# A Mamba-style mixer and a four-expert feed-forward on eight cores: PSUM banks and slot order of the first expert layer, the order table, and the final norms

### What is the reference?

```python
x = x + _layernorm(mixer(_layernorm(x)))          # in-projection, conv, silu, softplus gate, out-projection
# second layer on t = _layernorm(x), E = 4 experts, H = 1024, I = 4096
expert_idx = jnp.argmax(t @ W_router, axis=-1)
h = _gelu(einsum('th,ehi->tei', t, W1) + b1)      # only the chosen expert's row of h is used
y = h_chosen @ Wo + bo + t
y = _layer_norm(y, ln_gamma, ln_beta)             # first final norm
x = x + _layernorm(y)                             # second final norm, then the residual
```

### What does the change do?

- First expert layer: slots lie in seven banks (0 to 5 and 7), so only slots 7 to 10 share a bank. Even passes go over the slots in the order 4, 5, 6, 0, 7, 1, 8, 2, 9, 3, 10, and odd passes in the order 0 to 10. The waits for the GELUs follow from that.
- The order table `idxc` is made from the gather table by 19 single-column matmuls, eleven ScalarE copies of one row, and 16 small matmuls, in passes 4 to 14. The one-hot operands that VectorE built after each even pass are gone.
- The add of `bo` for `lb_tok` moves to the out-projection loop, straight from the normed tile (the reload from HBM is gone). VectorE does only weight copies in the passes.
- Router: the transposes of tiles 12 to 15 go to banks 4 and 5, the rank also waits for the previous position, and the inverse comes after rank and logits.
- Final norms: sums come from accumulators of the evacuation and of the second affine step, the sums of squares from a ScalarE Square with an accumulator, instead of `bn_stats` on VectorE. The residual add of every tile is on VectorE.

```diff
--- before
+++ after
...
@@ -251,18 +250,29 @@
         c = 1024 * chunk0(s)
         return T["xsT"][:, c:c + 8 * width(s)].rearrange("p (k j) -> p k j", j=width(s))
 
+
+    turns = ((4, 5, 6, 0, 7, 1, 8, 2, 9, 3, 10), tuple(range(NWIN)))
+
     def ps_slot(s):
 
-        c = 256 * (s // 6)
-        return PS[s % 6][:, c:c + width(s)]
+        c = 256 * (s // 7)
+        return PS[(0, 1, 2, 3, 4, 5, 7)[s % 7]][:, c:c + width(s)]
+
+    def ps_first(s):
+
+        return PS[s % 6][:, 0:width(s)]
 
     def f1_at(g, s):
 
-        return NWIN * (g - 1) + s + 1
+        return NWIN * (g - 1) + turns[g % 2].index(s) + 1
 
     def wc_at(g, s):
 
-        return NWIN * (g - 2) + s + 1
+        return NWIN * (g - 2) + turns[g % 2].index(s) + 1
+
+    def tp_bank(i):
+
+        return PB[6] if i < 12 else PB[4 + i % 2]
 
     def dt_buf(u):
 
...
@@ -311,6 +320,9 @@
                         s.dma_start(out=T[dst][:], in_=dr[src][:]).then_inc(S["cst2"], 16)
             for t in range(5):
                 sp_reload(s, t)
+            s.wait_ge(S["pz_ve"], 32)
+            s.wait_ge(S["xc_act"], 32)
+            s.dma_start(out=T["bo"][:], in_=dr["bgb_t"][0]).then_inc(S["bo"], 16)
             for t in range(NT):
                 n = 17 + t
                 s.wait_ge(S["x2_pl"], t + 1)
@@ -319,25 +331,17 @@
                 s.dma_start(out=ln2_tok[128 * t:128 * (t + 1), :], in_=ln2[t % 3][:]).then_inc(SL[t % 3], 16)
                 if 1 <= t <= NT - 5:
                     sp_reload(s, t + 4)
+                if t >= 1:
+                    sp_lb(s, t - 1)
+            sp_lb(s, NT - 1)
             s.wait_ge(S["sp_pe"], 64)
             s.dma_start(out=T["beta"][:], in_=dr["bgb_t"][2]).then_inc(S["beta"], 16)
-            s.wait_ge(S["op_pe"], NT)
-            s.dma_start(out=T["bo"][:], in_=dr["bgb_t"][0]).then_inc(S["bo"], 16)
-            for i in range(3):
-                s.wait_ge(SL[i], 16 * ((NT - 1 - i) // 3 + 1))
-            s.wait_ge(S["xt_pe"], NCH)
-            for t in range(2):
-                sp_lb_load(s, t)
-            for t in range(NT):
-                s.wait_ge(S["lb_ve"], t + 1)
-                s.dma_start(out=lb_tok[128 * t:128 * (t + 1), :], in_=T[f"lbo{t % 2}"][:]).then_inc(LS[t % 2], 16)
-                if t + 2 < NT:
-                    sp_lb_load(s, t + 2)
             s.wait_ge(S["f1_pe"], f1_at(63, 10))
             s.dma_start(out=T["gamma"][:], in_=dr["bgb_t"][1]).then_inc(S["gamma"], 16)
 
-        def sp_lb_load(s, t):
-            s.dma_start(out=T[f"lbi{t % 2}"][:], in_=ln2_tok[128 * t:128 * (t + 1), :]).then_inc(LL[t % 2], 16)
+        def sp_lb(s, t):
+            s.wait_ge(S["lb_ve"], t + 1)
+            s.dma_start(out=lb_tok[128 * t:128 * (t + 1), :], in_=T[f"lbo{t % 2}"][:]).then_inc(LS[t % 2], 16)
 
         def sp_reload(s, t):
             n = 17 + t
...
@@ -472,14 +476,7 @@
                     init_y(g, f + 5)
                 if f >= 2 and f - 2 < NT:
                     t = f - 2
-                    if t < NT - 2:
-                        g.wait_ge(GG[t % 5], 16 * (t // 5 + 1))
-                        g.wait_ge(S["nrm2_act"], t + 1)
-                        g.tensor_tensor(Y[t % 8][:], Y[t % 8][:], T[f"x2g{t % 5}"][:], ALU.add
-                                        ).then_inc(S["res_pl"], 1)
-                        g.wait_ge(S["res_pl"], t + 1)
-                    else:
-                        g.wait_ge(S["res_ve"], t - (NT - 2) + 1)
+                    g.wait_ge(S["res_ve"], t + 1)
                     g.indirect_dma_start(out=y_out, out_offset=bass.IndirectOffsetOnAxis(
                         ap=T["idxc"][:, t:t + 1], axis=0), in_=Y[t % 8][:], in_offset=None).then_inc(YS[t % 8], 16)
             for i in range(8):
@@ -537,12 +534,12 @@
                 if it == 0:
                     pe_xp(t, 30)
                     pe_xp(t, 31)
-                if 0 <= it - 5:
-                    pe_inverse(t, it - 5)
                 if 0 <= it - 4 < NT:
                     pe_rank(t, it - 4)
                 if 0 <= it - 3 < NT:
                     pe_logits(t, it - 3)
+                if 0 <= it - 5:
+                    pe_inverse(t, it - 5)
                 if it < NT:
                     pe_outproj(t, it, 1)
                 if 0 <= it - 2 < NT:
@@ -560,17 +557,20 @@
                     pe_win_transpose(t, s + 1)
                 pe_first_row(t, s, ereg)
             for g in range(2, 64):
-                if g >= 6 and g % 2 == 0 and g // 2 - 3 < NT:
-                    pe_order(t, g // 2 - 3)
-                for s in range(NWIN):
+                if g % 2 == 0 and 4 <= g <= 14:
+                    pe_order(t, g // 2 - 2)
+                for s in turns[g % 2]:
                     pe_expert(t, g, s)
             for c in range(16):
                 half, q = divmod(c, 8)
                 i, n = wq_of(c)
                 t.wait_ge(WQ[i], n)
                 for j in range(8):
-                    if c == 0 and j < 6:
-                        t.wait_ge(S["g_act"], NWIN * 31 + min(j + 6, 10) + 1)
+                    if c == 0 and j == 6:
+                        t.wait_ge(S["ord_ve"], 1)
+                    elif c == 0:
+                        s = min(j, 6)
+                        t.wait_ge(S["g_act"], NWIN * 31 + (s + 8 if s < 4 else s + 1))
                     elif half == 1 and q == 0:
                         t.wait_ge(S["ev_ve"], j + 1)
                     for k in range(4):
@@ -695,12 +695,16 @@
             t.wait_ge(S["ln2_act"], i + 1)
             if i == 0:
                 t.wait_ge(S["sp_act"], 24)
-            if i >= 1:
+            if i == 12:
+                t.wait_ge(S["sp_act"], 64)
+            if 1 <= i < 12:
                 t.wait_ge(S["oh_ve"], i)
-            if i >= 2:
+            if 2 <= i < 12:
                 t.wait_ge(S["pos_ve"], i - 1)
+            if i >= 14:
+                t.wait_ge(S["lt_act"], i - 1)
             for k in range(8):
-                ins = t.transpose(PB[6][:, 128 * k:128 * (k + 1)], ln2[i % 3][:, 128 * k:128 * (k + 1)], T["id_bf"][:])
+                ins = t.transpose(tp_bank(i)[:, 128 * k:128 * (k + 1)], ln2[i % 3][:, 128 * k:128 * (k + 1)], T["id_bf"][:])
             ins.then_inc(S["tp_pe"], 1)
 
         def pe_logits(t, i):
@@ -714,7 +718,10 @@
 
         def pe_rank(t, i):
             t.wait_ge(S["oh_ve"], i + 1)
-            t.wait_ge(S["lt_act"], min(i + 2, NT))
+            if i >= 1:
+                t.wait_ge(S["pos_ve"], i)
+            if i + 1 < 12:
+                t.wait_ge(S["lt_act"], i + 2)
             t.matmul(PS[6][:, 16:20], T["up_bf"][:], oh[:, i, :], start=True, stop=False, skip_group_check=True)
             if i == NT - 1:
                 t.wait_ge(S["n_act"], NT - 1)
@@ -729,12 +736,20 @@
             t.matmul(PS[7][:, 128:256], T["rowh"][:], T["colh"][:], start=(i == 0), stop=(i == NT - 1),
                      skip_group_check=True).then_inc(S["inv_pe"], 1)
 
-        def pe_order(t, i):
-
-
-            t.wait_ge(S["cx_ve"], i + 1)
-            t.matmul(PS[6][:, 0:32], T["colh"][:], T["rowh"][:, 0:32], start=(i == 0), stop=(i == NT - 1),
-                     skip_group_check=True).then_inc(S["cx_pe"], 1)
+        def pe_order(t, r):
+
+            if r >= 1:
+                t.wait_ge(S["or_act"], r)
+            if r < 5:
+                for c in range(4 * r, min(4 * r + 4, NCH)):
+                    j = 128 * (c - 4 * r)
+                    ins = t.matmul(PS[6][0:1, j:j + 128], T["sel"][:, c:c + 1], T["inv"][:], start=True, stop=True)
+                ins.then_inc(S["or_pe"], 1)
+            else:
+                for i in range(NT):
+                    ins = t.matmul(PS[6][:, i:i + 1], T["row"][0:1, 128 * i:128 * (i + 1)], T["negh"][0:1, 0:1],
+                                   start=True, stop=True)
+                ins.then_inc(S["oc_pe"], 1)
 
         def pe_win_transpose(t, s):
             for c in range(chunk0(s), chunk0(s) + width(s) // 128):
@@ -756,7 +771,7 @@
                 t.wait_ge(S["g_act"], s - 5)
             v = t.snap(ereg[s], min_val=0, max_val=1536)
             for k in range(8):
-                ins = t.matmul(ps_slot(s), wq[k // 4][:, bass.ds(v + 128 * (k % 4), 128)], xs_slot(s)[:, k, :],
+                ins = t.matmul(ps_first(s), wq[k // 4][:, bass.ds(v + 128 * (k % 4), 128)], xs_slot(s)[:, k, :],
                                start=(k == 0), stop=(k == 7), skip_group_check=True)
             ins.then_inc(S["f1_pe"], 1)
 
@@ -764,13 +779,15 @@
 
             m, kh = divmod(g, 2)
             t.wait_ge(S["wc_ve"], wc_at(g, s))
-            if kh == 0 and s < 6:
-                t.wait_ge(S["g_act"], NWIN * (m - 1) + min(s + 6, 10) + 1)
-            if kh == 1 and s >= 6:
-                t.wait_ge(S["g_act"], NWIN * m + s - 5)
+            if g == 2 and s == turns[0][0]:
+                t.wait_ge(S["g_act"], NWIN)
+            if g > 2 and kh == 0 and s < 7:
```

(155 more changed lines are left out.)

### What does the profiler show before the change?

The page is one execution under the profiler, slowest core; times in us unless marked ns, Lnnn a source line. Parts: engine busy times, 40 slices in busy tenths (PEclk is TensorE's granted clock), DMA queues, the critical chain, the costliest instruction groups (busy, mean ns, idle before and its releaser), DMA issues.

```text
span 1082.0 us, 18443 instructions; the slowest of 8 cores (1063.9 to 1082.0 us)
## 1 busy us (share of the span) xinstructions
PE 943.6 (87%) x6370; PEld 541.6 (50%) x6370; DVE 694.2 (64%) x1749; ACT 481.5 (45%) x899; POOL 296.1 (27%) x415
## 2 busy tenths in 40 slices
PE   2799998999999999427789889889889999999980
PEld 1444443334344454316677777777676444444430
DVE  4688777576847887745577777666563020396995
ACT  4465444677778874401344554454454000031322
POOL 4232211111035545333101010011013211247772
PEclk9899999999999999758999999999999999999995
DMA  9777557567244444333898999756658977976542
GB/s 226 168 125 126 76 78 104 81 94 100 33 92 125 135 147 156 127 97 104 154 196 175 181 190 186 135 101 102 115 99 123 237 108 116 168 182 215 184 165 97
DMA packets 56546, 146.71 MB, mean 136 GB/s; under 512 B 6435, under 2 KB 14883, under 8 KB 56454
## 3 DMA queue, kind: packets, MB, share of 16 engines
q0 software_dynamic: 41472, 101.83, 53.8%
q1 hardware_dynamic: 14982, 43.70, 12.3%
HBM read 187.82 MB, written 29.36 MB: 201 GB/s over the span
## 4 chain that ended last, share of the span: by engine, by line
PE 66%; DVE 11%; ACT 8%; issue 6%; DMA 4%; POOL 3%; another core or an unknown queue 1%; ACTq 1%; DVEq 0%; SPq 0%; POOLq 0%
PE ps L624 20%; PE ps L772 19%; PE ps L579 10%; PE ps L686 9%; ACT h L1294 6%; DVE Y L942 2%; DMA x2g<-x_tok,idxc 2%; PE ps L677 1%; PE ps L663 1%; DVE Y L948 1%; DVE fst L922 1%; DVE fst L923 1%; DMA x<-x_loc 1%; DVE acc L974 1%
## 5 line engine op out<-in xcount | busy, mean ns | idle before, releaser
L772 PE MATMUL ps<-xsT,wc 128*128 128x256 bf16 (+1 forms) x2728 | 282.2, 258 | 34.5 <-ACT h L1294 27.8
L772 PEld LDWEIGHTS ps<-xsT,wc 128*128 128x128 bf16 x2728 | 228.7, 98 | 87.2 <-DVE wc L1085 51.9
L1085 DVE COPY wc<-wq 128x512 bf16 x682 | 188.9, 296 | 101.6 <-PE ps L772 53.9
L1294 ACT ACTIVATE h<-ps,b1w 128x256 f32 (+1 forms) x352 | 156.9, 446 | 200.9 <-PE ps L772 143.7
L624 PE MATMUL ps<-lnT,win 128*128 128x512 bf16 (+1 forms) x1152 | 235.3, 360 | 5.4 <-issue 3.7
L624 PEld LDWEIGHTS ps<-lnT,win 128*128 128x128 bf16 x1152 | 101.5, 98 | 135.9 <-issue 24.6
L974 DVE SCALAR_TENSOR_TENSOR acc<-xs,conv_w,acc 128x512 f32<-128x512 bf16 x192 | 129.8, 745 | 0.0
L489 POOL DMA_DIRECT2D wq<-w_t x64 | 34.0, 532 | 306.1 <-DVE wc L1085 265.3
L686 PE MATMUL ps<-wout,y 128*128 128x512 bf16 x512 | 115.9, 379 | 0.0
L579 PE MATMUL ps<-wq,h 128*128 128x512 bf16 x512 | 110.7, 379 | 0.9 <-ACT h L1294 0.9
L1240 ACT ACTIVATE fsc<-fsc,eps 128x1 f32<-128x1 f32 x32 | 9.3, 290 | 195.4 <-DVE fsc L924 127.8
(11 more groups left out here) (173 smaller groups left out, 1033.6 us busy)
## 6 DMA issues: line engine op xcount, KB each, us to landing
wq<-w_t POOLq DMA_DIRECT2D x64, 512.0 KB, 7.1
x<-x_loc SPq DMA_DIRECT2D x32, 512.0 KB, 5.6
win<-w_in_t POOLq DMA_DIRECT2D x64, 256.0 KB, 4.5
x_tok<-x SPq DMA_DIRECT2D x16, 512.0 KB, 4.7
lb_tok<-lbo SPq DMA_DIRECT2D x16, 512.0 KB, 7.8
wq<-wo_t POOLq DMA_DIRECT2D x16, 512.0 KB, 7.0
h<-wo_t POOLq DMA_DIRECT2D x7, 1024.0 KB, 12.9
wout<-w_out_t POOLq DMA_DIRECT2D x8, 512.0 KB, 8.2
```

Source lines behind the costliest of these rows:

```text
L772: ins = t.matmul(ps_slot(s), wc[:, 512 * s + 128 * k:512 * s + 128 * (k + 1)], xs_slot(s)[:, 4 * kh + k, :], start=(kh == 0 and k == 0 and ...
L1085: v.tensor_copy(wc[:, 512 * s:512 * (s + 1)], wq[g % 3][:, bass.ds(r, 512)]).then_inc(S["wc_ve"], 1)
L1294: s.activation(h[:, bass.ds(v + hrow(m), width(w))], ps_slot(w), AF.Gelu, bias=T["b1w"][:, 32 * w + m:32 * w + m + 1]).then_inc(S["g_act"], 1)
```

### What were the times without the change?

| | before |
|---|---|
| time, median of 3 runs | 1079.62 us (1078.58 to 1081.88) |
| profiled execution's own time | 1083.81 us |
| span of its slowest core (core 5) | 1082.0 us |
| PE / DVE / ACT / POOL busy | 943.6 / 694.2 / 481.5 / 296.1 us |
| matmuls of the first expert layer (L772), busy / idle before | 282.2 / 34.5 us, of which 27.8 for the GELU (L1294) |
| weight copies on VectorE (L1085) | 188.9 us, 682 copies |
| GELUs (L1294) | 156.9 us, 352 |

### Did it help?

The kernel now needs 2.9% less time.

| | before | after |
|---|---|---|
| time, median | 1079.22 us (1078.58 to 1081.88, 4 runs) | 1051.71 us (1047.49 to 1051.98, 4 runs) |
| ratio after / before | | 0.9714, 95% interval 0.9687 to 0.9742: faster |
| profiled execution, span of the slowest core | 1082.0 us (core 5) | 1049.9 us (core 3) |
| first-layer matmuls, busy / idle before | 282.2 / 34.5 us | 272.9 / 7.4 us |

The quotient of the two medians is 0.9745; the ratio in the table, with its interval, is the record's own estimate.

The account below looks back on a forecast made before the run. TensorE, delayed by GELU waits, was taken to set the first expert layer's time. Rows -39, tail -6 and +2 (out-projection 5, router's end -3) sum to -43 us: 1037 us, 8 in 10 between 1026 and 1051.

Parts of the forecast that it names:

- The row: First expert layer: an unhindered row takes about 8.5 us, plus about 0.3 us of waiting at slot 0: 8.8 us.
- All the rows: First expert layer: 31 rows, each 1.25 us shorter, save 39 us, all on the path.
- the router's end: End of the router: the transposes wait less, which takes back 3 us.
- The extra work in the out-projection: Out-projection loop: the adds for lb_tok make VectorE the limit for about eight tiles, charged at 5 us.
- The tail: After TensorE's end: without four statistics passes a tile VectorE keeps up, leaving the last tile's latency; 6 us saved.

### Why the direction was right and the size too large

The forecast was 1037 us, 43 us less than before. The kernel took 1051.71 us by the median, 27.5 us less than the 1079.22 before it and 0.7 us above the top of the stated range; the ratio of 0.9714 makes it 31 us less, which is just inside. The main cause of the gain is the order of the slots. Before, a row of hidden units waited at its start for the GELUs of the row before, one by one 0.66 us apart; after, it does not, and a row takes 8.84 us instead of 10.05. With seven banks but the natural order in both passes a row took 10.51 us and the kernel 1102.26 us, in one run.

**The row, forecast at 8.8 us, took 8.84.** The mechanism was right: the waits behind the GELUs are gone. How the forecast split the row was off, and that the sum fits so closely is partly luck. It put the matmuls at 8.5 us and a wait for a GELU at 0.3 us a row; in the trace TensorE is busy 272.9 us in 31 rows, 8.80 a row, and waits 0.7 us for GELUs in all of them together. The trace of the kernel before also shows that VectorE's lighter load had no part in it. Its core 5, with the adds and one-hot operands in the passes, and later without them:
```profile
600.00:640.00 40.00, 36.06 (x357) 29.44 (x355) 30.43 (x104) 19.39 (x45) 4.22 (x8) 1.00 0.92 185
...
720.00:760.00 40.00, 35.70 (x350) 29.08 (x350) 24.55 (x88) 19.14 (x44) 4.27 (x8) 1.00 0.64 106
```
VectorE's busy time (the third pair) fell from 30.43 to 24.55 us, and the ordinary row took 10.05 us in both.

**All the rows, forecast at -39 us, gave -32.7.** 31 x 1.21 is 37.5 us. The forecast then counted nothing for the new order table. It costs 4.6 us in two rows: 3.73 us for 16 one-column f32 matmuls, shown as 32 records, and the rest beside a granted clock that fell to 0.50 for 3.4 us behind them. On the one core whose clock stayed at 1.00 the second of the two rows took 8.34 us instead of 10.00.

**The step that failed: the forecast took back 3 us at the router's end and had no term for what follows it, where 9.2 us were lost.** The router's own end, from the last matmul of the out-projection to the last one-hot matmul, gave 0.9 us (19.5 instead of 20.4). From there to pass 2 the cores took 51.2 us instead of 42.0. The forecast looked at TensorE's transposes and not at what SyncE's queue now holds. The queue issued its transfers in program order: a store to `lb_tok`, waiting for an add that VectorE does behind the window tables, stood ahead of the last store of the normed tiles, which the gather needs. On core 5 that store went out at 477.09 us instead of 453.53, and on the mean of the cores the gather began at 480.0 us instead of 470.8. With the stores in another order the gather began at 471.9 us, and the kernel took 1044.13 us.

**Not all of that loss comes back.** With the stores in another order pass 2 began 5.0 us earlier, and the stretch took 46.6 us. The last three stores to `lb_tok` and the load of `beta`, 2 MB, now fall between router and first pass, where the gather and then the weights are on the path. Gathered tiles took a median of 7.2 to 9.7 us to land (cores 4 to 7). With the same transfers held back behind the gather they took 4.2 to 4.3 (cores 0 to 3), as in the kernel before (3.9 to 4.5 on the same cores), but the next weights took 10.86 us instead of 7.15: the kernel took 1046.47 us, on another chip, no less than with only the order changed. The Trainium skill (Trainium Kernel Development and Optimization, Key Constraints) states that transfers issued from SyncE, ScalarE and GpSimd run on the same 16 DMA engines and interleave; these landing times agree. On cores 4 to 7 holding the transfers back did not bring pass 2 forward (510.4 us against 510.5), and what holds these cores stays open. Before, the stores were spread over the rows, where the DMA share was 0.92 and an ordinary row took no longer than later ones without them.

**The extra work in the out-projection, forecast at 5 us, cost about half of it.** The out-projection took 148.1 us from its first to its last matmul, 2.5 more than before. With the adds left out and the stores in another order the kernel took 1041.07 us, 3.1 less than with them, a difference that is not clear of the noise; in that trace the out-projection took 145.7 us against 147.5 with the adds.

**The tail, forecast at -6 us, gave -7.9.** VectorE's backlog shrank, as expected: it ends 12.3 us after the last matmul, on the slowest core, instead of 20.6. Two things can have done it: VectorE no longer makes four statistics passes a tile, and it no longer works beside GpSimd's residual adds. With the adds back on GpSimd in the new kernel the tail was 23.3 instead of 22.3 us and the time 1050.74, so they are worth 1 us there. In the kernel before, though, three of VectorE's steps at the end took 3.62, 2.93 and 2.92 us beside such adds, where the same step without one took 1.28: 5.6 us together. The forecast named only the statistics passes, and how the 7.9 us divide between the two is not shown.

Added up from the stages: +1.4 + 9.2 - 32.7 - 7.9 is -30.0 us, which is the fall of the mean span.

### What carries over to other kernels?

Where buffers are shared in pairs, start a pass with the ones that are not shared: with seven banks the order was worth 50.6 us here (1102.26 in one run against 1051.71), while the extra bank without it went with a longer row (10.51 us against 10.05). When a store is put into an existing queue, look at what its wait now holds back behind it, and at the last iterations above all, where the work it waits for may have been put elsewhere. Transfers moved off a stretch that did not need the DMA engines must land somewhere; ask which load is on the path there.

### What did the hardware show that was not expected?

- 16 one-column f32 matmuls with a single row of weights took 3.73 us and stand as 32 records in the trace, one every 0.112 us; a bf16 matmul of 256 columns in the rows follows the one before it after 0.109 us. The granted clock was 1.00 when they began; on five cores it fell to 0.50 within 0.6 us behind their end and on a sixth while they still ran, for 3.4 us each; on the seventh it fell while they ran, for 6.8 us; on the eighth it stayed at 1.00.
- A full-width f32 step on VectorE took 2.9 us and more beside a residual add on GpSimd, and 1.28 us without one, in the kernel before and again with the adds put back.
- A gather's issue on GpSimd took 1.68 and 1.93 us instead of 0.95 while VectorE made its three last adds. The timeline with the stores held back, core 4:
```profile
473.77 3.49 DVE L1111 TENSOR_TENSOR lbx<-ln,bo 128x1024 f32<-128x1024 bf16 x3
474.16 1.68 POOL L437 DMA_INDIRECT xg<-ln_tok,idxw  x1 [0.30 <-issue]
476.14 1.93 POOL L437 DMA_INDIRECT xg<-ln_tok,idxw  x1 [0.30 <-issue]
...
478.38 0.95 POOL L437 DMA_INDIRECT xg<-ln_tok,idxw  x1 [0.30 <-issue]
```
  The adds run from 473.77 to 477.26, and the two long issues lie within or across them. With the adds left out, the same two issues took 0.98 and 0.95 us on every core. The Trainium skill (SBUF — State Buffer, SBUF: two separate sides) states that a VectorE instruction with two inputs in SBUF and a GpSimd instruction that reads SBUF lock each other out of a shared port pair; the adds have two such inputs and the gather's issue reads `idxw`, and these rows agree with that.
